# Spectral layer, stage one: statistics, refills and weight loads in steps of two ring slots

**Profile.** How to read it: one execution, slowest core, us unless ns; L and a number is a source line. 1 busy time by engine, 2 the same in 40 slices (tenths; PEclk the granted TensorE clock), 3 DMA queues, 4 the chain that set the end, 5 groups by cost and what they waited for, 6 DMA issues and landing times.

```text
span 1476.5 us, 56792 instructions
## 1 busy us (share of the span) xinstructions
PE 1283.5 (87%) x25666; PEld 846.8 (57%) x25666; DVE 1098.4 (74%) x2155; ACT 589.9 (40%) x844; POOL 115.2 (8%) x124
## 2 busy tenths in 40 slices
PE   5788889779787766764899999999999999999997
PEld 1334434334335766664666666666666666666664
DVE  4789888988885645442288788888878888888886
ACT  1324424423425544442444444444444444444332
POOL 0000000000002322222200101001010010000000
PEclk9999999999998999998999999999999999999999
DMA  9999999999995999996589999999999999999996
GB/s 315 328 308 324 308 322 306 318 291 293 321 290 190 335 363 364 360 368 213 174 315 362 368 378 351 397 363 370 378 346 395 364 369 384 364 354 359 368 370 254
DMA packets 349880, 491.02 MB, mean 333 GB/s; under 512 B 11562, under 2 KB 216394, under 8 KB 349642
## 3 DMA queue, kind: packets, MB, share of 16 engines
q1 hardware_dynamic: 338442, 470.62, 92.5%
q0 software_dynamic: 2496, 8.40, 2.5%
q10 hardware_dynamic: 8704, 8.39, 1.6%
HBM read 344.76 MB, written 142.61 MB: 330 GB/s over the span
## 4 chain that ended last, share of the span: by engine, by line
PE 61%; issue 5%; DMA 1%; ACT 0%; POOL 0%; DVE 0%; DVEq 0%; ACTq 0%; POOLq 0%
PE psum L778 17%; PE psum L790 15%; PE psum L801 10%; PE psum L751 10%; PE psum L765 9%; DMA work<-mixed_modes 0%; POOL work L349 0%; DVE ring L623 0%; DMA mixed_modes<-work 0%; ACT work L434 0%; ACT work L423 0%; ACT work L448 0%; ACT L448 0%; ACT work L433 0%; POOL work L338 0%
## 5 line engine op out<-in xcount | busy, mean ns | idle before, releaser
L623 DVE TENSOR_TENSOR ring<-psum,ring 128x512 f32<-128x512 f32 x512 | 329.3, 685 | 141.6 <-PE psum L801 136.2
L448 ACT ACTIVATE work<-psum 128x1024 f32<-128x1024 f32 x256 | 248.4, 1023 | 390.7 <-PE psum L790 390.6
L617 DVE STREAM_TRANSPOSE work<-ring 128x2048 f32<-128x2048 f32 x128 | 294.5, 2301 | 44.7 <-PE psum L778 44.7
L674 PE MATMUL psum<-ring,const 64*64 64x512 f32 x2048 | 253.0, 635 | 64.9 <-ACT work L378 33.5
L494 DVE BATCH_NORM_STATS2 cells<-ring 128x6 f32<-128x256 f32 x800 | 263.7, 410 | 60.9 <-DMA ring<-x 60.8
L778 PE MATMUL psum<-work,w_cur 32*64 32x512 f32 x4096 | 266.5, 600 | 1.6 <-issue 0.7
L790 PE MATMUL psum<-const,spectrum 64*128 64x256 f32 x2048 | 249.5, 383 | 0.0
L801 PEld LDWEIGHTS psum<-const,work 64*128 64x128 f32 x4096 | 157.9, 139 | 117.4 <-issue 103.0
L790 PEld LDWEIGHTS psum<-const,spectrum 64*128 64x128 f32 x2048 | 185.8, 188 | 20.7 <-issue 1.1
L751 PE MATMUL psum<-ring,work 128*64 128x64 f32 x4096 | 142.3, 234 | 61.4 <-issue 58.2
L674 PEld LDWEIGHTS psum<-ring,const 64*64 64x64 f32 x2048 | 79.8, 141 | 195.5 <-issue 147.2
(11 more groups left out here) (65 smaller groups left out, 567.1 us busy)
## 6 DMA issues: line engine op xcount, KB each, us to landing
ring<-x SPq DMA_DIRECT2D x256, 512.0 KB, 8.4
ring<-x SPq DMA_DIRECT2D x128, 1024.0 KB, 9.8
out<-ring SPq DMA_DIRECT2D x128, 1024.0 KB, 7.0
ring<-w SPq DMA_DIRECT2D x128, 512.0 KB, 8.0
mixed_modes<-work ACTq DMA_DIRECT2D x32, 256.0 KB
work<-mixed_modes POOLq DMA_DIRECT2D x16, 512.0 KB, 10.2
const<-table SPq DMA_DIRECT2D x1, 722.0 KB, 4.2
spare<-table SPq DMA_DIRECT2D x4, 0.0 KB
```

The costliest lines, as they stand in the source:

```text
L448: nc.scalar.activation(tail_cell[u % 2][:, :, i:i + 3:2, :].rearrange("p m r q -> p r m q"), psum[:, 2 * i:2 * i + 2, :].rearrange("p r (m ...
L617: nc.vector.transpose(xt[u % 2], x_flat[u % USLOTS]).then_inc(xt_ready, 1)
L623: ins = nc.vector.tensor_tensor(row, psum[:, bank, :], row, ALU.add)
L674: ins = nc.tensor.matmul(psum[C * g:C * (g + 1), r, :], fw[rows, j, :], duo_slot[(2 * two + g) % XSLOTS][rows, :, C * j:C * (j + 1)], star ...
```

**Starting point.**

| what | value |
|---|---|
| device time, median of three | 1482.58 us (1477.72 to 1482.6) |
| the profiled execution, its own time | 1478.32 us |
| its span in the profile | 1476.5 us |
| busy in the span: TensorE, VectorE, ScalarE, GpSimd | 1283.5, 1098.4, 589.9, 115.2 us |
| busy between 12 and 438 us: TensorE, VectorE, ScalarE | 349.40, 360.66, 147.28 us |
| DMA between 12 and 438 us | share 0.98, 311 GB/s |
| 438 to 448, 448 to 458, 458 to 468, 468 to 478 us: DMA | 327, 314, 206, 4 GB/s |
| mixing, 478 to 660 us: DMA | share 1.06, 354 GB/s |

**Computes.**

```python
# x: (8, 256, 256, 64) float32, w0, w1: (32, 32, 64, 64, 2), res_w: (64, 64), res_b: (64,)
def _gn(v, G=32, eps=1e-5):                     # per image and group of 2 channels
    g = v.reshape(B_, H_, W_, G, C_ // G)
    m = jnp.mean(g, axis=(1, 2, 4), keepdims=True)
    s = jnp.var(g, axis=(1, 2, 4), keepdims=True)
    return ((g - m) / jnp.sqrt(s + eps)).reshape(v.shape)
...
# x_in = _gn(x)
res = jnp.einsum('nhwi,io->nhwo', x_in, res_w) + res_b
x_ft = jnp.fft.rfft2(xt, s=(r, r), norm='ortho')      # xt: x_in, channels first
blk0, blk1 = x_ft[:, :, :m, :m], x_ft[:, :, r - m:, :m]   # m = 32 modes
out0 = jnp.einsum('nixy,xyio->noxy', blk0, W0)
out1 = jnp.einsum('nixy,xyio->noxy', blk1, W1)
...                                             # put back into a zero spectrum
y = jnp.fft.irfft2(out_ft, s=(r, r), norm='ortho')
return x + silu(y + res)
```

**Patch.** Everything in stage one that went by four ring slots goes by two. The refill of x waits for two slots; the first weights are loaded by two slots. bn_stats covers two slots and two groups in each instruction: the two groups are interleaved, so that the even and odd halves of the six results belong to one group each, and there are 16 instructions for two slots, again of 128x256 elements. The statistics of two images have separate cells, so `early`, its copy and the separate tile `spread` go. The pieces of the sums follow single two-slot batches: squares after the second of eight, variance after the fourth, scale after the fifth; the squares before came after the first quarter, the variance after the half, the scale after three quarters. TensorE's two sums of an image come after q = 1 and q = 4 of `along_h` in place of 1 and 2; ScalarE's root after copy 5 in place of 7.

```diff
--- before.py
+++ after.py
@@ -34,9 +34,7 @@
 DUOS = CHUNK // DUO
 XSLOTS = 8
 BANK = 512
-STATROWS = 64
-MACROS = R // STATROWS
-PER_MACRO = STATROWS // CHUNK
+PAIRED = CHUNKS // 2
 FILLS = C // 4
 GK = KW // 4
 BAND = 4
@@ -48,7 +46,9 @@
 PAIRS = (0, 2, 1, 3)
 TAIL = 4
 TURN_BANKS = (0, 1, 2, 3)
-ROOT_AT, SPECTRUM_AT = 7, (11, 12, 13, 15)
+SQUARES_AT, VAR_AT, SCALE_AT = 1, 3, 4
+TOTALS_AT = (1, 4)
+ROOT_AT, SPECTRUM_AT = 5, (11, 12, 13, 15)
 
 
 WAVES = 2 * MODE + 1
@@ -121,9 +121,7 @@
         w_quad = sb("w_quad", [P, 2, C])
         w_cur = sb("w_cur", [P, 2, 2, C])
         scale_quad = sb("scale_quad", [P, 2, N])
-        cells = sb("cells", [P, MACROS, GROUPS, 6])
-        early = sb("early", [P, GROUPS, 6])
-        spread = sb("spread", [P, MACROS, GROUPS, 2])
+        cells = sb("cells", [P, 2, PAIRED, GROUPS, 3])
         sums = sb("sums", [P, GROUPS])
         mean = sb("mean", [P, GROUPS])
         rstd = sb("rstd", [P, GROUPS])
@@ -241,19 +239,18 @@
                              ).then_inc(res_loaded, 16)
             sp.dma_start(bias[0:1, 0:C], res_b.rearrange("(a o) -> a o", a=1)).then_inc(res_loaded, 16)
 
-            def refill(n, macro):
-
-                sp.wait_ge(stats_done, CHUNKS * n + PER_MACRO * (macro + 1))
-                sp.wait_ge(fw_done, CHUNKS * n + PER_MACRO * (macro + 1))
-                for j in range(PER_MACRO):
-                    s = (macro % 2) * PER_MACRO + j
-                    load_duos(s, R // DUO * n + STATROWS // DUO * (macro + 2) + DUOS * j)
+            def refill(n, two):
+
+                sp.wait_ge(stats_done, CHUNKS * n + 2 * (two + 1))
+                sp.wait_ge(fw_done, CHUNKS * n + 2 * (two + 1))
+                for k in (2 * two, 2 * two + 1):
+                    load_duos(k % XSLOTS, DUOS * (CHUNKS * n + k + XSLOTS))
 
             for n in range(N - 1):
-                for macro in range(MACROS):
-                    refill(n, macro)
-            for macro in range(MACROS - 2):
-                refill(N - 1, macro)
+                for two in range(PAIRED):
+                    refill(n, two)
+            for two in range(PAIRED - XSLOTS // 2):
+                refill(N - 1, two)
 
 
             def load_weights(s, it):
@@ -264,11 +261,11 @@
                                  rows[:, ds(4 * it + s % 4, 1), part * GK // 2:(part + 1) * GK // 2, :]
                                  ).then_inc(w_loaded[s], 16)
 
-            for macro in range(2):
-                sp.wait_ge(stats_done, CHUNKS * (N - 1) + PER_MACRO * (MACROS - 1 + macro))
-                sp.wait_ge(fw_done, CHUNKS * (N - 1) + PER_MACRO * (MACROS - 1 + macro))
-                for s in range(4 * macro, 4 * macro + 4):
-                    load_weights(s, 0)
+            for s in range(0, XSLOTS, 2):
+                sp.wait_ge(stats_done, CHUNKS * N - XSLOTS + s + 2)
+                sp.wait_ge(fw_done, CHUNKS * N - XSLOTS + s + 2)
+                load_weights(s, 0)
+                load_weights(s + 1, 0)
             with sp.Fori(0, 7) as it:
                 for s in range(XSLOTS):
                     sp.wait_ge(mix_done, 4 + 8 * it + s + 1)
@@ -481,39 +478,39 @@
                 ins.then_inc(dve_step, 1)
                 dve.wait_ge(dve_step, STEPS * n + steps[0])
 
-            means = cells[:, :, :, 1:5:3]
-            moments = cells[:, :, :, 2:6:3]
-
-            def measure(n, macro, target):
-
-                for j in range(PER_MACRO):
-                    dve.wait_ge(x1_loaded[(macro % 2) * PER_MACRO + j], 32 * (2 * n + macro // 2 + 1))
-                s = (macro % 2) * PER_MACRO
-                rows = ring[:, s:s + PER_MACRO, :].rearrange("p s (h two c) -> p (s h) two c", two=2, c=C)
-                for g in range(GROUPS):
-                    ins = nc.vector.bn_stats(target[:, g, :], rows[:, :, :, 2 * g:2 * g + 2])
-                ins.then_inc(stats_done, PER_MACRO)
+            means = [cells[:, a, :, :, 1] for a in range(2)]
+            moments = [cells[:, a, :, :, 2] for a in range(2)]
+
+            def measure(n, two):
+
+                s = 2 * two % XSLOTS
+                for k in (2 * two, 2 * two + 1):
+                    dve.wait_ge(x1_loaded[k % XSLOTS], 32 * (2 * n + k // XSLOTS + 1))
+                rows = ring[:, s:s + 2, :].rearrange("p s (h c) -> p (s h) c", c=C)
+                for g in range(0, GROUPS, 2):
+                    ins = nc.vector.bn_stats(cells[:, n % 2, two, g:g + 2, :].rearrange("p e k -> p (e k)"),
+                                             rows[:, :, 2 * g:2 * g + 4].rearrange("p h (e c) -> p h c e", e=2))
+                ins.then_inc(stats_done, 2)
 
             def sum_means(n):
                 dve.wait_ge(stats_done, CHUNKS * (n + 1))
 
-                nc.vector.tensor_reduce(sums[:, :], means.rearrange("p m g s -> p g m s"), AX.XY, ALU.add
+                nc.vector.tensor_reduce(sums[:, :], means[n % 2].rearrange("p m g -> p g m"), AX.X, ALU.add
                                         ).then_inc(sums_ready, 1)
 
             def sum_squares(n):
                 steps[0] = 0
                 dve.wait_ge(totals_ready, 2 * n + 1)
                 step(n, nc.vector.tensor_scalar(mean[:, :], psum[:, 2, 0:GROUPS],
-                                                1.0 / (P * MACROS * 2), None, ALU.mult))
-
+                                                1.0 / (P * PAIRED), None, ALU.mult))
+
+                spread = means[n % 2]
                 step(n, nc.vector.tensor_tensor(
-                    spread[:, :, :, :], means,
-                    mean[:, :].rearrange("p (a g b) -> p a g b", a=1, b=1).to_broadcast([P, MACROS, GROUPS, 2]),
-                    ALU.subtract))
-                step(n, nc.vector.tensor_tensor(spread[:, :, :, :], spread[:, :, :, :], spread[:, :, :, :], ALU.mult))
-                step(n, nc.vector.scalar_tensor_tensor(spread[:, :, :, :], spread[:, :, :, :],
-                                                       float(STATROWS * 2), moments, ALU.mult, ALU.add))
-                nc.vector.tensor_reduce(sums[:, :], spread[:, :, :, :].rearrange("p m g s -> p g m s"), AX.XY, ALU.add
+                    spread, spread,
+                    mean[:, :].rearrange("p (a g) -> p a g", a=1).to_broadcast([P, PAIRED, GROUPS]), ALU.subtract))
+                step(n, nc.vector.tensor_tensor(spread, spread, spread, ALU.mult))
+                step(n, nc.vector.scalar_tensor_tensor(spread, spread, float(CHUNK * 8), moments[n % 2], ALU.mult, ALU.add))
+                nc.vector.tensor_reduce(sums[:, :], spread.rearrange("p m g -> p g m"), AX.X, ALU.add
                                         ).then_inc(sums_ready, 1)
 
             def find_var(n):
@@ -541,20 +538,19 @@
                                         ).then_inc(chan_ready, 1)
                 assert steps[0] == STEPS
 
-            for macro in range(MACROS):
-                measure(0, macro, cells[:, macro])
+            for two in range(PAIRED):
+                measure(0, two)
             for n in range(N - 1):
 
                 sum_means(n)
-                measure(n + 1, 0, early)
-                sum_squares(n)
-                dve.wait_ge(stats_done, CHUNKS * (n + 1) + PER_MACRO)
-                nc.vector.tensor_scalar(cells[:, 0, :, :], early[:, :, :], 1.0, None, ALU.mult)
-                measure(n + 1, 1, cells[:, 1])
-                find_var(n)
-                measure(n + 1, 2, cells[:, 2])
-                find_scale_of_image(n)
-                measure(n + 1, 3, cells[:, 3])
+                for two in range(PAIRED):
+                    measure(n + 1, two)
+                    if two == SQUARES_AT:
+                        sum_squares(n)
+                    elif two == VAR_AT:
+                        find_var(n)
+                    elif two == SCALE_AT:
+                        find_scale_of_image(n)
             sum_means(N - 1)
             sum_squares(N - 1)
             find_var(N - 1)
@@ -706,8 +702,8 @@
                                                    skip_group_check=True)
                 if q % 4 == 3:
                     ins.then_inc(fh_done, 1)
-                if q in (1, 2):
-                    total(n, q - 1)
+                if q in TOTALS_AT:
+                    total(n, TOTALS_AT.index(q))
 
             for two in range(CHUNKS // 2):
                 along_w(0, two)
```

**Outcome.** Faster: a run takes 3.3% less time than it did.

The changed kernel takes 1431.83 us (median of four runs, 1430.16 to 1433.45) beside 1481.34 us for the kernel before: a ratio of 0.967, 95% interval 0.965 to 0.969, so 49.5 us less.

A forecast was written before the change was run, and what follows sets the result against it. It took stage one as bound by a loop between loads and their readers, not one engine. Savings of 18 us over seven images and 5 us from the scale, 23 us in sum, gave 1460 us, 1446 to 1475 in 8 of 10 cases.

The forecast's parts named there:

- gaps in the loads: Stage one: each refill of four slots cuts the load rate from about 350 to 115 to 180 GB/s, every 13 to 15 us.
- the mixing stays as it is: The mixing after stage one: bound by its weight loads, so its own length was forecast not to change.
- step on the scale: End of stage one: the scale after five eighths removes most waits of ScalarE and TensorE, about 5 us before the mixing.
- The loads at full rate: Stage one's loads: at 350 GB/s, an image of 16.78 MB takes 48 us.
- The failed step: Stage one, time per image: estimated 51 us, from 48 us of loads, TensorE and VectorE at 47 to 50, small waits.
- The base: Stage one in the kernel before: an image takes 174.92 - 121.17 = 53.75 us, from which the saving was counted.
- The count: Stage one: 2.5 to 3 us less for each of seven images, about 18 us.
- The way to the other side: VectorE in stage one: interleaved reading adds 0.1 us per bn_stats, 61 us an image, about 1540 us; slower by over 0.5%: 0.06.

**Why the prediction was wrong: the gaps closed, and were worth twice as much.**

The prediction was 1460 us, 1446 to 1475; the time is 1431.83 us. It said that gaps in the loads bound stage one, that handing over two slots in place of four would close them, and that the mixing stays as it is. That held. The sizes did not, nor did its step on the scale: it counted 23 us, and 49.5 were measured.

**The main cause.** In the kernel before, VectorE waited until four of eight ring slots had landed, held all four for 10.5 us of bn_stats, and freed them together. The other four land in 12.3 us, so the refill was issued only 1.8 us before the loads ahead of it had landed. No load landed less than 3.9 us after its issue, so the rate fell, to 78 GB/s in the first such gap. Other work of VectorE is not needed for that: in the first image it does nothing between its batches, and the third still starts 14.0 us after the second. Over the whole stage VectorE had to wait for loads ahead of 25 of its 32 batches, so there the sums between batches delayed nothing. With four slots on both sides put back into the changed kernel, and all else kept, it took 1478.2 us, and its loads ran at 308 GB/s in place of 346. With only the release put back to four it took 1434.7 us, with only the start 1435.8 us. Either one alone gives nearly the whole gain; the two coarse sides together cost 46.4 us. In that coarse kernel VectorE was the last that a refill waited for in all 27 refills from 12 to 388 us; in the kernel before it was in 20 of 27, TensorE in seven. And with coarse hand-over but half of the bn_stats, a hold of 5.3 us for most batches, it took 1434.0 us: the hold of VectorE is what did not fit.

**The loads at full rate.** It took 350 GB/s and 48 us an image from the rates between the dips. The changed kernel sustains 346 GB/s from 12 to 388 us, 16.78 MB in 48.5 us. The Trainium skill, "DMA: Bandwidth & Descriptors", section Specifications, states about 358 GB/s as the HBM limit of one core; the mean of the trace stays 3% under it, though slices of 2 us right behind a gap reached 389 GB/s in the coarse kernel. The same page, in the section Measured, has 425 GB/s for 16 MB issued from GpSimd with the other core idle; no run here shows such a rate in stage one.

**The failed step: 51 us an image.** The prediction put 51 us where the loads alone want 48, adding small waits because TensorE and VectorE were busy 47 to 50 us of it. Measured from the first to the last sum of an image it is 345.5/7 = 49.4 us, 1.6 us less, or 11 us over seven images. The added waits overlap with loads once slots come free early: with half of the bn_stats left out, VectorE lost 152 us of busy time in stage one and the time stayed at 1432.6 us.

**The base.** It took 53.75 us an image from a single interval; over seven images it was 383.4/7 = 54.8 us. So an image gained 5.4 us, not 2.5 to 3: 37.9 us over seven in place of 18. (2.5 to 3 us over seven is 17.5 to 21; it took a value near the low end.)

**The count.** It took seven images. The first gained too, 6.4 us up to its sum (60.1 in place of 66.5 us), since its last batch started at 54.72 in place of 55.90 us and took 5.3 in place of 10.5 us. Together 44.3 us up to the last sum, against 18 forecast.

**The scale.** It gave 5 us to the earlier scale at the end of the stage, from ScalarE's wait of 8.38 us for it and TensorE's of 5.74 us behind. With the scale alone put back to its late place the changed kernel took 1432.4 us, 0.6 us more, within the spread of the runs. The stretch from the last sum to the mixing became only 1.4 us shorter (26.2 in place of 27.6 us). ScalarE's waits for the scale between 12 and 380 us sum to 14.8 us with the late scale in the changed kernel, the longest 3.1 us, where the kernel before had 36.1 us, the longest 8.4: most of that wait went with the fine hand-over, whatever the place of the scale. (With the root earlier, the changed kernel has 19.9 us of waits for the variance there instead, the longest 3.8.) Whether an early scale helps while the hand-over is coarse is not settled: the coarse kernel with the early scale is 0.2% below the kernel before (0.998, 0.997 to 1.000), and that holds the separate cells and the earlier first weights as well. The first weights by four slots were not tried alone.

**The way to the other side.** It feared that bn_stats would be slower when it reads two groups interleaved. Sixteen take 5.33 us, 0.333 us each, against 10.54/32 = 0.329 us before: no slower that matters.

**What to carry to other kernels.**

Where a consumer waits for a whole half of a ring and gives back that half whole, add its hold and the time from issuing a load to its landing, and set the sum against the time in which the other half lands: here 10.5 us of hold against 12.3 us left 1.8 us, and a load needed at least 3.9. Work that the engine does between batches counts only where it outlasts its wait for the loads. Make one side finer, the start or the release, and the refills come early enough; the second side then brought 3 to 4 us at most. When gaps of that kind close, the stage runs at the rate seen between the gaps, so forecast that rate for all images, the first too, and don't add waits of engines that still fit.

The Trainium skill, "Trainium Kernel Development and Optimization", section Best Practices, advises to double-buffer so that loads overlap with compute. The kernel before did so, with two halves of four slots; put back into the changed kernel, that coarse hand-over cost 46.4 us.

**What the runs showed of the hardware.**

- Bn_stats over 128x256 elements costs 0.33 us whether it reads one group of two channels or two groups interleaved (5.33 us for 16, 10.54 us for 32).
- A load of 512 KB took 3.9 us from issue to landing at the least, and 8.4 in the median, in the kernel before.
- A single queue of loads held 346 GB/s for 376 us, at a DMA share of 1.09; a share of 0.98 went with 312 GB/s. A share of 1.0 was thus not a full stage.
- TensorE's granted clock from 12 to 388 us rose from 0.95 to 0.99 when its stalls went, and the matmuls along w took 606 ns in place of 635 in the mean. After the stall of 5.74 us ahead of 442.81 us the 32 matmuls of the kernel before took 5.27 us; those at 399.44 us of the changed kernel, after 0.26 us, took 3.66. The granted clock of the former (442.8 to 448.1 us) is 0.69 in the mean, a part at 1.2 GHz and the rest at 2.4; that of the latter is 1.00, all of it at 2.4 GHz:

```profile
399.44 3.66 PE L670 MATMUL psum<-ring,const 64*64 64x512 f32 x32 [0.26 <-ACT work L375]
```
